# A recurrence in guessed chunks: growth term folded into the cross product, FFN and value work spread over the guess moves, the last polar products re-associated, the check of the guesses done on rows

## The chip, the cores and the metric

The kernel runs on one core of a Trainium2 chip. The metric is the time of one execution in device microseconds (us). Three runs of the kernel before took 126.68, 126.90 and 127.23 us, median 126.9. One execution was recorded with a profile; its trace covers a span of 125.0 us.

## The reference

The input x has 8 batches of 512 time steps of 128 channels. `xn` is its layernorm. All is float32.

```python
def polar_orthogonal(W, iters=12):
    X = W / (jnp.linalg.norm(W) + 1e-08)
    # 12 times: X = 1.5 * X - 0.5 * (X @ X.T @ X)
O_lh, O_rh = polar_orthogonal(W_lh), polar_orthogonal(W_rh)
q, v = xn @ Wq.T, xn @ Wv.T
def step(h, q_t):                       # over the 512 time steps, one after the other
    h_new = rms(h @ O_lh.T + q_t @ O_rh.T)
    return h_new, h_new
attn = (qs * v) @ Wc.T                  # qs: the 512 states h_new
real = xn @ cos(theta + theta_noise)
imag = xn @ sin(phi + phi_noise)
out = x + attn + sqrt(real * real + imag * imag)
```

## The kernel before

**Tiling.** The 8 sequences of 512 steps are cut into 128 chunks of 32 steps, and the 128 partitions hold one chunk each, so that one product serves the same step of all chunks. A chunk's start state is the end of the chunk ahead of it, which isn't known at first. The kernel guesses the start states, runs the chunks from step 4 to their end (the first pass, states only), takes the ends as the start states of the following chunks, and runs all 32 steps again with outputs (the second pass). Then it checks that the ends of the second pass agree with the guesses; a flag that all engines read tells whether another pass is needed. In the profiled execution none was.

**Stages of the span.** 0 to 6 us: loads and the first products. 6 to 27.3: twelve polar iterations for both matrices, and beside them layernorm (statistics on VectorE, the normalised tiles XN on GpSimd in fours, L327). 27.3 to 33.5: the products of the results (M, MT, OL, NT, O2, G; L945 to L960) and four "hops" (L972 to L982) that make the guessed start state. Then the first pass in 14 "moves" of two steps each (m = 0 to 13, the guess moves, each with its new state W written by VectorE at L756), to about 73; the second pass in 16 moves (m = 14 to 29) to 120.6; the check and the end to 125.0.

**A polar iteration** is per matrix: GRAM = XᵀX (TensorE, L921, from PX), PP = 1.5 I − 0.5 GRAM (VectorE, L624), NEXT = X·PP (L936) and NEXTT = its transpose (L938), copied by ScalarE to PX (L422) and PXT (L425). After the last GRAM only the transposes are made (L945, copied by VectorE at L644 as OT), then OL (L947), M = OTᵀ·WQ (L951, copy L646) and MT (L952); then four transposes of XN tiles (L914), and NT (L956), which takes M's copy.

**A guess move** keeps the state W unnormalised (VectorE, L756), beside the sum of its squares (ScalarE, SQE, L474) and the root r of that (L455). TensorE transposes W (L995), VectorE copies it (WT, L699), TensorE forms Y and P from it (L1056, L1057). The norm of the coming state needs three sums over a row: |Y|² (ScalarE, SQY, L511), |u|² of the input's part u (VectorE, SQU, L744) and the cross sum of W and a product of u (VectorE, SQM to CROSS, L730). GROWN = r²|u|²/C (VectorE, L722) is the start value of the cross sum:

```python
dve.tensor_scalar(GROWN[:, :], SSU[:, j // 2:j // 2 + 1], SSE[:, m % 2:m % 2 + 1], 1.0 / C,
                  ALU.mult, ALU.mult).then_inc(grown_ready, 1)
```

ScalarE takes the root RT of the whole (L515, waits for CROSS and SQY), and VectorE makes W from it (L756). UZ holds the input parts of two steps; TensorE makes them (L1004, L1007, L1008, waiting behind Y and P in its queue) and ScalarE copies them (L482).

**Side work in a move.** TensorE works in program order, so what stands in its queue ahead of the next transpose or Y delays it. Such work: transposes of XN (L914), value products (L1025, four to a bank; eight banks are copied whole to VT, the last of them by VectorE at L801 in move 10), and the FFN products, one of 256 columns after the other (L1017, four for a unit of two steps; FFN_A puts unit 0 into move 12 and unit 1 into move 13). A unit goes on to ScalarE (FSQ, squares of 512 columns, L493), GpSimd (FS, the sum, L336), ScalarE (FR, the root, L500) and GpSimd (XF, plus x, L341).

**From the first pass to the second.** After W(13): its sum of squares, DIAG = I/r (VectorE, L708), the product EDGE (L989, W times DIAG: the normalised ends, transposed), copied by VectorE (L695); REND (ScalarE, L460), its shift by a chunk (L993) and RSTART (L464). Y(14) takes EDGE, and WMID (L715) takes RSTART.

**The end.** OUT (VectorE, L774) is stored by queue SP (L263) in nine stores. The check forms DIAG from the last state's root, the normalised ends by a product (L1092), their copy (L827), the difference to the guesses (L829), its square (L832), a product that sums over the channels and takes off the allowed size (L1095, L1097), a comparison with a sum (L834) and the FLAG (L837). VectorE and SP wait until all stores have landed (SP: L267) before they load FLAG and branch.

## Time and profile before

| what | value |
|---|---|
| three runs, median | 126.9 us (126.68 to 127.23) |
| span of the profiled execution | 125.0 us |
| TensorE (PE) busy | 114.3 us, 91% of the span |
| weight loads (PEld) busy | 90.3 us |
| VectorE (DVE) busy | 88.4 us, 71% |
| ScalarE (ACT) busy | 82.1 us, 66% |
| GpSimd (POOL) busy | 67.6 us, 54% |
| first pass, 35.9 to 73.0 us | TensorE busy 34.98 us of 37.10 |
| second pass, 73.0 to 120.6 us | TensorE busy 44.99 us of 47.60 |
| granted clock of TensorE | 1.00 in every stage to 120.6, 0.90 in the rest |

The profiled execution's own time is not given beside its span. The median of the runs is 1.9 us longer than the span, and that lies around it. Busy shares are averages over stages with different limits: a busy TensorE can still be waiting in places for the one operand that comes last. A row of the timeline gives the start, the duration, the engine, the line, the operation, and in brackets the idle time ahead of it with what ended it. Ends of products on TensorE are modelled; starts on one queue show its pace.

### The profile page before, as it was taken

The page shows a single profiled execution, that of the slowest core. Times are in us where ns is not written, and L with a number is a line of the kernel's source. Part 1 is how long each engine was busy: PE and PEld are TensorE (multiplying, and loading weights), DVE is VectorE, ACT ScalarE, POOL GpSimd, SP SyncE. Part 2 cuts the span into 40 slices and gives each one's busy share as a digit, 9 for nine tenths or more (in the row PEclk, how much of TensorE's full clock was granted, in tenths as well). Part 3 has the DMA queues.
Part 4 walks back from the last instruction along what each step waited for, and adds up shares of the span by engine and source line. Part 5 has one row for each costly group of instructions (what it writes and reads, how often), then busy time and mean ns, then how long its engine had stood idle before and what let it go on. Part 6 is the DMA issues. An engine that isn't in the chain of part 4 may idle for free.

```text
span 125.0 us, 2658 instructions
## 1 busy us (share of the span) xinstructions
PE 114.3 (91%) x699; PEld 90.3 (72%) x699; DVE 88.4 (71%) x386; ACT 82.1 (66%) x308; POOL 67.6 (54%) x112
## 2 busy tenths in 40 slices
PE   6989999989998989899979999899999999998761
PEld 6988888879995867667857887666767676775640
DVE  4356777676567877777776657787887888788761
ACT  4145656687468888997869767667777766776410
POOL 6434988777027365400000229877777878777510
PEclk9999999999999999999999999999999999999998
DMA  3985000000000000000000000020202112020211
GB/s 101 276 277 207 3 0 8 0 0 0 5 0 0 0 0 3 0 5 0 0 0 3 0 5 3 3 84 0 84 0 84 39 56 84 0 84 0 84 47 45
DMA packets 3343, 4.96 MB, mean 40 GB/s; under 512 B 448, under 2 KB 1344, under 8 KB 3328
## 3 DMA queue, kind: packets, MB, share of 16 engines
q1 hardware_dynamic: 3024, 4.46, 10.7%
q0 software_dynamic: 160, 0.26, 0.7%
q8 instruction: 6, 0.10, 0.3%
q14 instruction: 9, 0.07, 0.2%
q10 hardware_dynamic: 144, 0.07, 0.2%
HBM read 2.69 MB, written 2.10 MB: 38 GB/s over the span
## 4 chain that ended last, share of the span: by engine, by line
PE 74%; DVE 10%; issue 6%; ACT 4%; POOL 3%; DVEq 1%; ACTq 0%
PE bank L1037 10%; PE bank L1017 10%; PE bank L1056 8%; PE bank L921 6%; PE bank L936 6%; PE bank L995 5%; PE bank L938 4%; PE bank L1025 4%; PE bank L1057 4%; PE bank L1004 3%; PE bank L914 2%; PE bank L1076 2%; PE bank L873 2%; DVE W L756 2%; PE bank L1008 2%
## 5 line engine op out<-in xcount | busy, mean ns | idle before, releaser
L327 POOL TENSOR_SCALAR XN<-X,MV,RSTD 128x128 f32<-128x128 f32 x32 | 25.0, 796 | 15.4 <-DVE RSTD L614 15.4
L336 POOL TENSOR_TENSOR FS<-FSQ 128x256 f32<-128x256 f32 x16 | 11.7, 728 | 22.3 <-DVE DIAG L708 19.8
L1017 PE MATMUL bank<-CS,XNT 128*128 128x256 f32 x64 | 16.5, 380 | 0.0
L1037 PE MATMUL bank<-WCT,PV 128*128 128x128 f32 x64 | 14.7, 311 | 1.1 <-DVE OUT L774 0.4
L474 ACT ACTIVATE SQE<-W 128x129 f32<-128x129 f32 x30 | 9.4, 313 | 7.6 <-DVE W L756 7.3
L1056 PE MATMUL bank<-PXT,WT 128*128 128x128 f32 x58 | 13.9, 321 | 0.5 <-DVE WT L699 0.5
L1056 PEld LDWEIGHTS bank<-PXT,WT 128*128 128x128 f32 x58 | 8.6, 188 | 6.8 <-DVE WT L699 5.3
L1037 PEld LDWEIGHTS bank<-WCT,PV 128*128 128x128 f32 x64 | 9.5, 188 | 5.3 <-issue 1.9
L756 DVE SCALAR_TENSOR_TENSOR W<-UZ,RT,bank 128x129 f32<-128x129 f32 x30 | 10.5, 350 | 3.7 <-ACT RT L515 2.8
L774 DVE SCALAR_TENSOR_TENSOR OUT<-bank,RINV,XF 128x128 f32<-128x128 f32 x32 | 11.1, 348 | 2.5 <-PE bank L1037 1.0
L367 POOL TENSOR_TENSOR PV<-VT,WT 128x128 f32<-128x128 f32 x16 | 7.3, 458 | 9.1 <-issue 8.8
L1017 PEld LDWEIGHTS bank<-CS,XNT 128*128 128x128 f32 x64 | 11.6, 201 | 0.8
L995 PE MATMUL bank<-IDENT,W 128*128 128x128 f32 x29 | 9.2, 317 | 2.8 <-DVE W L756 2.5
L341 POOL TENSOR_TENSOR XF<-X,FR 128x256 f32<-128x256 f32 x16 | 11.6, 726 | 0.0
L699 DVE COPY WT<-bank 128x128 f32<-128x128 f32 x28 | 8.2, 292 | 4.3 <-PE bank L995 4.1
L1057 PE MATMUL bank<-O2T,WT 128*128 128x128 f32 x58 | 11.2, 275 | 0.0
L624 DVE SCALAR_TENSOR_TENSOR PP<-bank,IDENT 128x128 f32<-128x128 f32 x22 | 6.4, 292 | 6.4 <-PE bank L921 5.1
L995 PEld LDWEIGHTS bank<-IDENT,W 128*128 128x128 f32 x29 | 4.0, 139 | 9.4 <-DVE W L756 9.2
L750 DVE SCALAR_TENSOR_TENSOR bank<-UZ,RT,bank 128x128 f32<-128x128 f32 x29 | 10.2, 351 | 0.6
L422 ACT COPY PX<-bank 128x128 f32<-128x128 f32 x20 | 5.3, 266 | 7.6 <-PE bank L936 7.6
L936 PE MATMUL bank<-PP,PXT 128*128 128x128 f32 x44 | 9.2, 290 | 0.9 <-DVE PP L624 0.3
L1004 PE MATMUL bank<-MNT,XNT 128*128 128x256 f32 x32 | 9.6, 380 | 0.0
(187 smaller groups left out, 289.6 us busy)
## 6 DMA issues: line engine op xcount, KB each, us to landing
X<-in_L_attn_x_dram SPq DMA_DIRECT2D x8, 256.0 KB, 5.9
out_dram<-OUT SPq DMA_DIRECT2D x7, 256.0 KB, 2.0
out_dram<-OUT SPq DMA_DIRECT2D x2, 128.0 KB, 2.1
WP<-in_L_attn_W_rh_dram ACTq DMA_DIRECT2D x1, 64.0 KB, 2.0
WP<-in_L_attn_W_lh_dram SPq DMA_DIRECT2D x1, 64.0 KB, 2.2
ANG<-in_L_ffn_theta_dram POOLq DMA_DIRECT2D x1, 64.0 KB, 3.7
WV<-in_L_attn_Wv_dram SPq DMA_DIRECT2D x1, 64.0 KB, 3.4
ANG<-in_L_ffn_phi_dram POOLq DMA_DIRECT2D x1, 64.0 KB, 3.5
```

The costliest lines, as they stand in the source:

```text
L327: pool.tensor_scalar(XN[:, t, :], X[:, t, :], MV[:, t, 0:1], RSTD[:, t:t + 1], ALU.subtract, ALU.mult).then_inc(S["xn_done"], 1)
L336: pool.tensor_tensor(FS[:, f % 2, :, :], FSQ[:, f % 2, :, 0:P], FSQ[:, f % 2, :, P:2 * P], ALU.add).then_inc(S["ffn_sum"], 1)
L341: pool.tensor_tensor(XF[:, 2 * f:2 * f + 2, :], X[:, 2 * f:2 * f + 2, :], FR[:, f % 2, :, :], ALU.add).then_inc(S["xf_done"], 1)
L756: dve.scalar_tensor_tensor(out=W[:, 0:E], in0=UZ[:, uz(j + 1), 0:E], scalar=RT[:, j:j + 1], in1=PB[:, 0:E], op0=ALU.mult, op1=ALU.add).the ...
L774: dve.scalar_tensor_tensor(out=OUT[:, j, :], in0=OUT_BANKS[j % 3], scalar=RINV[:, j:j + 1], in1=XF[:, j, :], op0=ALU.mult, op1=ALU.add).th ...
L936: pe.matmul(NEXT[m][:, 0:P], PXT[it % 2][m][:, :], PP[m][:, :], start=True, stop=True).then_inc(S["next_done"], 1)
L995: pe.transpose(TB[:, 0:P], W[:, 0:P], IDENT[:, :]).then_inc(t_done, 1)
L1004: pe.matmul(b[:, 0:2 * P], XNT[:, tile(2 * q)], MNT[:, 0:2, :].rearrange("p a c -> p (a c)"), start=True, stop=True)
L1017: last = pe.matmul(FB[:, i * 2 * P:(i + 1) * 2 * P], XNT[:, tile(2 * f + i)], CS[:, :], start=True, stop=True)
L1037: pe.matmul(OUT_BANKS[j % 3], PV[:, j % 4, :], WCT[:, :], start=True, stop=True).then_inc(S["y_done"], 1)
L1056: pe.matmul(YB[:, 0:P], stationary(m), OT[0][:, :], start=True, stop=True).then_inc(y1_done, 1)
L1057: pe.matmul(PB[:, 0:P], stationary(m), O2T[:, :], start=True, stop=True).then_inc(y2_done, 1)
```

## The change

The change has five parts.

1. **Growth term.** GROWN and its wait are gone. SQU writes |u|² into a spare column E of UZ's fourth row, the state keeps its root r in column E of W, and the cross sum runs over 130 columns in place of 128: its last term is r·|u|², times r by the instruction's scale. The order SQU, then CROSS, is now the same in every guess move.
2. **FFN and value products spread.** The FFN units 0 and 1 are cut into quarters of 128 columns (two instructions each) that stand in moves 1, 3, 5, 7 (unit 0), 9, 10, 11, 12 (unit 1), with FSQ of unit 0 in move 8 and of unit 1 in move 13. The copy of the last value bank is halved over moves 10 and 11.
3. **Polar order.** An iteration's products come in the order NEXT0, NEXT1, NEXTT0, NEXTT1. In the last iteration the second matrix's GRAM is formed from its transpose (the left Gram product X·Xᵀ, in place of XᵀX), and M = PP·(Xᵀ-side times WQ): A = x_t times WQ is formed at once after that GRAM and copied by ScalarE (XWQ), and M and MT are products of PP1 and XWQ. The transpose OT of the second matrix and its copy are gone.
4. **Work between engines.** DIAG (at the end of the first pass) and the clip of ANG move from VectorE to GpSimd; GpSimd forms FS of both early units behind DIAG. SIZE2 is gone.
5. **Check in row form.** The guesses are kept as GUESSED (VectorE, from W(13), ahead of EDGE's copy). In the last move the difference to them is formed on the unnormalised rows (DIFF), squared and summed by ScalarE, compared by VectorE (SAME, ahead of the last OUT), and one product with one column counts the rows; FLAG follows. The wait for the stores stands behind the load of FLAG and the branch.

```diff
+    NEXTS = [(0, 1)] * (POLAR_ITERS - 2) + [(0,)]
+    NEXTTS = [(0, 1)] * (POLAR_ITERS - 2) + [(1, 0)]
...
-    FFN_A = {m: m - 12 for m in range(GUESSES - 2, GUESSES + 14)}
-    V7_COPIED = 10
+    FFN_EARLY = 2
+    FFN_OF = {m: m - 12 for m in range(GUESSES - 1, GUESSES + 14)}
+    FFN_SQUARED = {8: 0, **FFN_OF}
+    QUARTERS_A = {1: (0, 0), 3: (0, 1), 5: (0, 2), 7: (0, 3), 10: (1, 1), 11: (1, 2), 12: (1, 3)}
+    QUARTERS_B = {9: (1, 0)}
+    V7_COPIED = {10: 0, 11: 1}
...
-            sp.wait_ge(S["stored"], 16 * len(STORES))
...
             sp.end_ifs()
+            sp.wait_ge(S["stored"], 16 * len(STORES))
...
+                if i == 3:
+                    pool.wait_ge(S["turn_c"], 3)
+                    pool.tensor_scalar(ANG[:, :, :], ANG[:, :, :], SIN_MAX, -SIN_MAX, ALU.min,
+                                       ALU.max).then_inc(S["turn_d"], 1)
+            pool.wait_ge(S["ident_ready"], 2)
+            pool.wait_ge(einv_ready, 1)
+            pool.tensor_scalar(DIAG[:, :], IDENT[:, :], EINV[:, 0:1], None, ALU.mult).then_inc(diag_ready, 1)
+            for f in range(FFN_EARLY):
+                ffn_sum(f)
...
+            act.wait_ge(S["a_done"], 1)
+            act.copy(XWQ[:, :], NEXT[1][:, 0:P]).then_inc(S["a_copied"], 1)
...
+            act.wait_ge(S["diff_done"], 1)
+            act.activation(DIFF2[:, :], DIFF[:, :], ACT.Square, accum_out=SSD[:, 0:1]).then_inc(S["ssd_ready"], 1)
...
-            def grown(m, j):
...
-                dve.tensor_scalar(GROWN[:, :], SSU[:, j // 2:j // 2 + 1], SSE[:, m % 2:m % 2 + 1], 1.0 / C,
-                                  ALU.mult, ALU.mult).then_inc(grown_ready, 1)
-            def cross(m, j):
-                dve.wait_ge(S["uz_copied"], m + 1)
                 dve.wait_ge(r_ready, m + 1)
-                dve.wait_ge(grown_ready, m)
-                dve.tensor_tensor_reduce(out=SQM[:, 0:P], in0=W[:, 0:P], in1=UZ[:, uz(j) + 3, 0:P],
-                                         scale=norm_of(m), scalar=GROWN[:, 0:1], op0=ALU.mult, op1=ALU.add,
+                dve.tensor_tensor_reduce(out=SQM[:, 0:E + 1], in0=W[:, 0:E + 1], in1=UZ[:, uz(j) + 3, 0:E + 1],
+                                         scale=norm_of(m), scalar=0.0, op0=ALU.mult, op1=ALU.add,
                                          accum_out=CROSS[:, 0:1]).then_inc(cross_ready, 1)
...
-                                         accum_out=SSU[:, j // 2:j // 2 + 1]).then_inc(ssu_ready, 1)
+                                         accum_out=UZ[:, uz(j) + 3, E:E + 1]).then_inc(ssu_ready, 1)
...
+            def guess_kept():
+                dve.tensor_scalar(GUESSED[:, :], W[:, 0:P], EINV[:, 0:1], None, ALU.mult).then_inc(S["guessed"], 1)
+            def guess_missed():
+                dve.scalar_tensor_tensor(out=DIFF[:, :], in0=W[:, 0:P], scalar=RINV[:, STEPS - 3:STEPS - 2],
+                                         in1=GUESSED[:, :], op0=ALU.mult,
+                                         op1=ALU.subtract).then_inc(S["diff_done"], 1)
+            def rows_compared():
...
+                dve.scalar_tensor_tensor(out=SAME[:, :], in0=SSG[:, :], scalar=TOL * TOL, in1=SSD[:, :],
+                                         op0=ALU.mult, op1=ALU.is_ge).then_inc(S["same_row"], 1)
...
-                    if m - 1 in ROWS_AT:
-                        entry_squared(m, j)
-                    grown(m, j)
+                    entry_squared(m, j)
                     cross(m, j)
                 if ends_pass(m + 1):
-                    end_prepared(m)
+                    inverses_of_entry(m)
                 second(m, j)
                 end(m, j)
...
-                elif m + 1 < GUESSES:
-                    entry_squared(m + 1, j + 2)
-                if m == V7_COPIED:
+                if m in V7_COPIED:
+                    half = V7_COPIED[m]
                     dve.wait_ge(S["v7_done"], 2)
-                    dve.tensor_copy(VT[:, (BATCHES - 1) * BANK:], VB[BATCHES - 1][:, :]).then_inc(S["v7_copied"], 1)
+                    dve.tensor_copy(VT[:, (BATCHES - 1) * BANK + half * 2 * P:(BATCHES - 1) * BANK + (half + 1) * 2 * P],
+                                    VB[BATCHES - 1][:, half * 2 * P:(half + 1) * 2 * P]).then_inc(S["v7_copied"], 1)
+                if m + 1 == GUESSES:
+                    guess_kept()
                 transposed(m + 1)
...
-                    dve.wait_ge(S["rinv_done"], STEPS // 2 - 1)
-                    dve.tensor_scalar(DIAG[:, :], IDENT[:, :], RINV[:, STEPS - 3:STEPS - 2], None,
-                                      ALU.mult).then_inc(diag_ready, 1)
+                    guess_missed()
                 inverses(m, j)
                 written(j)
+            rows_compared()
             written(STEPS - 1)
 
-            dve.wait_ge(t_done, LAST + 1)
-            dve.tensor_copy(edge_new(EDGE[CHECK % 2]), ends(TB[:, 0:P])).then_inc(S["edges"], 1)
...
             dve.wait_ge(S["same_tot"], 1)
...
-            dve.tensor_scalar(FLAG[:, 0:1], SAME[:, :], P - 0.5, None, ALU.is_lt).then_inc(S["flag_ready"], 1)
-            dve.wait_ge(S["stored"], 16 * len(STORES))
+            dve.tensor_scalar(FLAG[:, 0:1], YB[0:1, 0:1], B * (NCHUNK - 1) - 0.5, None,
+                              ALU.is_lt).then_inc(S["flag_ready"], 1)
...
-                                  stop=True).then_inc(S["gram_done"], 1)
+                        if m in NEXTS[it - 1]:
+                            pe.wait_ge(S["px_copied"], it * 2 + m - 1)
+                            pe.matmul(GRAM[m][:, 0:P], PX[m][:, :], PX[m][:, :], start=True,
+                                      stop=True).then_inc(S["gram_done"], 1)
+                        else:
+                            x_t = PXT[it % 2][m]
+                            pe.wait_ge(pxt_copied[m], it + 1)
+                            pe.matmul(GRAM[m][:, 0:P], x_t[:, :], x_t[:, :], start=True,
+                                      stop=True).then_inc(S["gram_done"], 1)
+                            pe.matmul(NEXT[m][:, 0:P], x_t[:, :], WQ[:, :], start=True,
+                                      stop=True).then_inc(S["a_done"], 1)
...
                 if it < POLAR_ITERS - 1:
-                    for m in range(2):
+                    for m in NEXTS[it]:
                         pe.wait_ge(pxt_copied[m], it + 1)
                         pe.wait_ge(S["pp_done"], it * 2 + m + 1)
                         pe.matmul(NEXT[m][:, 0:P], PXT[it % 2][m][:, :], PP[m][:, :], start=True,
                                   stop=True).then_inc(S["next_done"], 1)
+                    for m in NEXTTS[it]:
+                        pe.wait_ge(pxt_copied[m], it + 1)
+                        pe.wait_ge(S["pp_done"], it * 2 + m + 1)
                         pe.matmul(NEXTT[m][:, 0:P], PP[m][:, :], PXT[it % 2][m][:, :], start=True,
                                   stop=True).then_inc(S["nextt_done"], 1)
-            for m in (1, 0):
-                pe.wait_ge(pxt_copied[m], POLAR_ITERS)
-                pe.wait_ge(S["pp_done"], (POLAR_ITERS - 1) * 2 + m + 1)
-                pe.matmul(NEXTT[m][:, 0:P], PP[m][:, :], PXT[(POLAR_ITERS - 1) % 2][m][:, :], start=True,
-                          stop=True).then_inc(S["nextt_done"], 1)
+            pe.wait_ge(pxt_copied[0], POLAR_ITERS)
+            pe.wait_ge(S["pp_done"], POLAR_ITERS * 2 - 1)
+            pe.matmul(NEXTT[0][:, 0:P], PP[0][:, :], PXT[(POLAR_ITERS - 1) % 2][0][:, :], start=True,
+                      stop=True).then_inc(S["nextt_done"], 1)
+            pe.wait_ge(S["a_copied"], 1)
+            pe.wait_ge(S["pp_done"], POLAR_ITERS * 2)
+            pe.matmul(GRAM[1][:, 0:P], PP[1][:, :], XWQ[:, :], start=True, stop=True).then_inc(S["m_done"], 1)
             pe.matmul(NEXT[0][:, 0:P], PXT[(POLAR_ITERS - 1) % 2][0][:, :], PP[0][:, :], start=True,
                       stop=True).then_inc(S["ol_done"], 1)
-            pe.wait_ge(pxt_copied[1], POLAR_ITERS + 1)
-            pe.matmul(GRAM[1][:, 0:P], OT[1][:, :], WQ[:, :], start=True, stop=True).then_inc(S["m_done"], 1)
-            pe.matmul(GRAM[0][:, 0:P], WQ[:, :], OT[1][:, :], start=True, stop=True).then_inc(S["mt_done"], 1)
+            pe.matmul(GRAM[0][:, 0:P], XWQ[:, :], PP[1][:, :], start=True, stop=True).then_inc(S["mt_done"], 1)
...
+            def ffn_quarter(f, i):
+                if f == 0 and i == 0:
+                    pe.wait_ge(S["cs_done"], 1)
+                elif i == 0:
+                    pe.wait_ge(S["ffn_sq"], f)
+                last = pe.matmul(FB[:, i * P:(i + 1) * P], XNT[:, tile(2 * f + i // 2)],
+                                 CS[:, i % 2 * P:(i % 2 + 1) * P], start=True, stop=True)
+                if i == 3:
+                    last.then_inc(S["ffn_done"], 1)
...
-            pe.wait_ge(wt_ready, LAST + 1)
-            pe.wait_ge(diag_ready, CHECK + 1)
-            pe.matmul(TB[:, 0:P], W[:, 0:P], DIAG[:, :], start=True, stop=True).then_inc(t_done, 1)
-            pe.matmul(YB[0:1, 0:P], MINUS_TOL2[:, :], SIZE2[:, :], start=True, stop=False)
-            pe.wait_ge(S["diff2_done"], 1)
-            pe.matmul(YB[0:1, 0:P], ONES[:, 0:1], DIFF2[:, :], start=False, stop=True).then_inc(S["same_tot"], 1)
+            pe.wait_ge(S["same_row"], 1)
+            pe.matmul(YB[0:1, 0:1], SAME[:, :], FOLLOWED[:, :], start=True, stop=True).then_inc(S["same_tot"], 1)
```

Row orders around three places follow, as the program has them. First TensorE at the end of the polar iterations, before (bank0 and bank1 are GRAM, bank4 and bank5 the transposes NEXTT, PX0/PX1 and PXT the two matrices and their transposes):

```order
L921 MATMUL bank0<-PX0 128x128
L921 MATMUL bank1<-PX1 128x128
L945 MATMUL bank5<-PXT1_1,PP1 128x128
L945 MATMUL bank4<-PXT0_1,PP0 128x128
L947 MATMUL bank2<-PP0,PXT0_1 128x128
L951 MATMUL bank1<-WQ,PXT1_0 128x128
L952 MATMUL bank0<-PXT1_0,WQ 128x128
L914 MATMUL bank6<-IDENT,XN 128x128 x4
L956 MATMUL bank1<-PXT0_0,M 128x128
```

The same place after the change:

```order
L940 MATMUL bank0<-PX0 128x128
L945 MATMUL bank1<-PXT1_1 128x128
L947 MATMUL bank3<-WQ,PXT1_1 128x128
L973 MATMUL bank4<-PXT0_1,PP0 128x128
L977 MATMUL bank1<-XWQ,PP1 128x128
L978 MATMUL bank2<-PP0,PXT0_1 128x128
L980 MATMUL bank0<-PP1,XWQ 128x128
L932 MATMUL bank6<-IDENT,XN 128x128 x4
L984 MATMUL bank1<-PXT0_0,M 128x128
```

M (bank1) comes from XWQ and PP1 in the fourth row behind GRAM of the first matrix, OL stands between M and MT, and no row reads the copied transpose PXT1_0 any more.

VectorE in guess move 5, from the copy of the transposed state to the new state W, before:

```order
L699 COPY WT1<-bank2 128x128
L744 ISA SQU,SSU<-UZ 128x129
L744 ISA SSU 128x1
L722 TENSOR_SCALAR GROWN<-SSU,SSE 128x1
L730 ISA SQM,CROSS<-W,UZ,GROWN,RT 128x128
L730 ISA CROSS 128x1
L750 SCALAR_TENSOR_TENSOR bank1<-UZ,RT,bank1 128x128
L756 SCALAR_TENSOR_TENSOR W<-UZ,RT,bank1 128x129
```

and after:

```order
L714 COPY WT1<-bank2 128x128
L748 ISA SQU,UZ<-UZ 128x129
L748 ISA UZ 128x1
L734 ISA SQM,CROSS<-W,UZ 128x130
L734 ISA CROSS 128x1
L754 SCALAR_TENSOR_TENSOR bank1<-UZ,W,bank1 128x128
L760 SCALAR_TENSOR_TENSOR W<-UZ,RT,bank1 128x129
```

The row between the sum of |u|² and the cross sum is gone, and the cross sum reads 130 columns.

TensorE from the end of guess move 12's state to Y of the second pass (CS are the FFN's cosines and sines, XNT the normalised tiles, EDGE0 the normalised ends), before:

```order
L995 MATMUL bank2<-IDENT,W 128x128
L1025 MATMUL bank4<-XNT,WVT 128x256
L1056 MATMUL bank0<-PXT0_0,WT1 128x128
L1057 MATMUL bank1<-O2T,WT1 128x128
L1004 MATMUL bank7<-MNT,XNT 128x256
L1007 MATMUL bank7<-MNT,XNT 128x128
L1008 MATMUL bank7<-MNT,XNT 128x128
L1017 MATMUL bank5<-CS,XNT 128x256 x2
L1025 MATMUL bank4<-XNT,WVT 128x256
L989 MATMUL bank2<-DIAG,W 128x128
L993 MATMUL bank6<-REND,SHIFTED 128x1
L1056 MATMUL bank0<-PXT0_0,EDGE0 128x128
```

and after:

```order
L1023 MATMUL bank2<-IDENT,W 128x128
L1060 MATMUL bank4<-XNT,WVT 128x256
L1091 MATMUL bank0<-PXT0_0,WT1 128x128
L1092 MATMUL bank1<-O2T,WT1 128x128
L1032 MATMUL bank7<-MNT,XNT 128x256
L1035 MATMUL bank7<-MNT,XNT 128x128
L1036 MATMUL bank7<-MNT,XNT 128x128
L1060 MATMUL bank4<-XNT,WVT 128x256
L1017 MATMUL bank2<-DIAG,W 128x128
L1021 MATMUL bank6<-REND,SHIFTED 128x1
L1091 MATMUL bank0<-PXT0_0,EDGE0 128x128
```

The four FFN instructions of 256 columns ahead of the value product and EDGE's product (L989, after: L1017) are gone from here; their quarters stand in earlier moves.

## Rows read from the trace of the kernel before

**Rows 1.** Head of the page.
```profile
span 125.0 us, 2658 instructions
```

**Rows 2.** Windows: stretch, length, PE, PEld, DVE, ACT, POOL busy, clock, DMA, GB/s.
```profile
35.90:73.00 37.10, 34.98 (x212) 27.55 (x210) 26.33 (x126) 29.96 (x109) 10.12 (x13) 1.00 0.00 1
...
120.60:125.00 4.40, 0.96 (x7) 0.25 (x5) 1.55 (x7) 0.00 (x0) 0.00 (x0) 0.90 0.12 35
```

**Rows 3.** Timeline, end of the polar iterations: start, duration, instruction, idle before.
```profile
26.50 0.69 DVE L624 SCALAR_TENSOR_TENSOR PP<-bank,IDENT 128x128 f32<-128x128 f32 x2 [0.49 <-PE bank L921]
...
27.89 0.48 DVE L644 COPY PXT<-bank 128x128 f32<-128x128 f32 x2
...
28.22 0.49 PE L951 MATMUL bank<-WQ,PXT 128*128 128x128 f32 x2
...
29.20 0.44 PE L956 MATMUL bank<-PXT,M 128*128 128x128 f32 x2
```

**Rows 4.** Chain of waits: start, duration, what.
```profile
28.93 0.44 PE bank L914 x4
...
68.47 0.87 PE bank L1017 x4
...
120.75 0.35 DVE OUT L774
```

**Rows 5.** Timeline, guess move 5.
```profile
48.15 3.13 POOL L327 TENSOR_SCALAR XN<-X,MV,RSTD 128x128 f32<-128x128 f32 x4 [2.25 <-DVE RSTD L614]
...
48.59 0.28 DVE L744 CUSTOM_DVE_ANT_0 SQU<-UZ 128x129 f32<-128x129 f32 x1
...
48.99 0.21 DVE L722 TENSOR_SCALAR GROWN<-SSU,SSE 128x1 f32<-128x1 f32 x1
...
49.26 0.28 ACT L511 ACTIVATE SQY<-bank 128x128 f32<-128x128 f32 x1 [0.15 <-PE bank L1056]
...
49.38 0.41 DVE L730 CUSTOM_DVE_ANT_0 SQM<-W,UZ,GROWN 128x128 f32<-128x128 f32 x1 [0.17 <-DVE GROWN L722]
49.43 0.19 ACT L511 ACTIVATION_READ_ACCUMULATOR SQY<-bank 128x1 f32 x1
...
49.89 0.29 ACT L515 ACTIVATE RT<-SSY,CROSS 128x1 f32<-128x1 f32 x1 [0.27 <-DVE CROSS L730]
...
50.29 0.35 DVE L756 SCALAR_TENSOR_TENSOR W<-UZ,RT,bank 128x129 f32<-128x129 f32 x1 [0.22 <-ACT RT L515]
```

**Rows 6.** VectorE's timeline over the first pass.
```profile
39.54 0.35 DVE L756 SCALAR_TENSOR_TENSOR W<-UZ,RT,bank 128x129 f32<-128x129 f32 x1 [0.22 <-ACT RT L515]
...
54.16 0.41 DVE L730 CUSTOM_DVE_ANT_0 SQM<-W,UZ,GROWN 128x128 f32<-128x128 f32 x1 [0.17 <-DVE GROWN L722]
...
55.25 0.35 DVE L756 SCALAR_TENSOR_TENSOR W<-UZ,RT,bank 128x129 f32<-128x129 f32 x1 [0.21 <-ACT RT L515]
...
62.77 0.35 DVE L756 SCALAR_TENSOR_TENSOR W<-UZ,RT,bank 128x129 f32<-128x129 f32 x1 [0.27 <-ACT RT L515]
...
63.50 0.69 DVE L801 COPY VT<-bank 128x512 f32<-128x512 f32 x1
...
71.26 0.35 DVE L756 SCALAR_TENSOR_TENSOR W<-UZ,RT,bank 128x129 f32<-128x129 f32 x1
...
75.06 0.35 DVE L756 SCALAR_TENSOR_TENSOR W<-UZ,RT,bank 128x129 f32<-128x129 f32 x1
```

**Rows 7.** Timeline, from the first pass to the second.
```profile
72.08 0.29 ACT L460 ACTIVATE REND<-SSE,EINV 128x1 f32<-128x1 f32 x1
...
72.98 0.28 DVE L695 COPY EDGE<-bank 128x120 f32<-128x120 f32 x1 [1.37 <-PE bank L989]
...
73.62 0.59 ACT L493 ACTIVATE FSQ<-bank 128x512 f32<-128x512 f32 x1
```

**Rows 8.** Timeline, end.
```profile
122.73 0.14 DVE L837 TENSOR_SCALAR FLAG<-SAME 1x1 int32<-1x1 f32 x1
```

**Rows 9.** Waits of SP's queue: us in total, times, longest.
```profile
SPq L267 <- DMA out_dram<-OUT: 0.7, 1, 0.7
```

165 lines of the change are left out of this document (77 added, 88 removed).

## The prediction

> **What bounds the kernel now.** I began with the head of the page: the span is 125.0 us [rows 1], the median of the three runs 126.9, and what lies around the span, 1.9 us, I take as unchanged; every term below is a piece of the span, and the sum is taken off the median. Then the windows by stage. In the first pass TensorE is busy 34.98 us of 37.10 at a granted clock of 1.00, and GpSimd only 10.12 [rows 2]. So this stage has little free room on TensorE, but what costs time in it is read from the waits, not from the 94%. VectorE's timeline gives the pace: each move ends in a W. From W at 50.29 [rows 5] to W at 55.25 [rows 6] two moves take 4.96 us, 2.48 each. I call that the floor of a move with the present work. From 39.54 to 62.77 nine moves take 23.23 [rows 6], 0.91 more than nine floors; from 62.77 to 71.26 three moves take 8.49, 1.05 more than three; from 71.26 to 75.06 one W to the next takes 3.80, 1.32 more than one floor. These three excesses, the end of the polar part and the end of the kernel are the places that the change touches. The sixteen moves of the second pass keep their instructions, and enter with nothing.
>
> **Polar end.** M starts at 28.22, behind the copies of the transposes that VectorE begins at 27.89; those come after PP, written from 26.50 to 27.19 [rows 3]. In the new order M needs only PP1 (27.19) and XWQ. XWQ's copy is one ScalarE operation on 128x128 from a bank, for which the square of such a bank, 0.28, is the nearest row [rows 5]; its product stands right behind the last GRAM, so that the copy lies beside PP. With one semaphore step M starts near 27.25, 0.97 earlier. What follows hangs on NT, which starts at 29.20, 0.98 behind M [rows 3]. In the new order M, OL and MT and four transposes stand ahead of NT in TensorE's queue. Four such transposes take 0.44 [rows 4], so 0.11 for an instruction and 0.22 for a product of two: 3 x 0.22 + 0.44 = 1.10. NT starts near 28.35: **−0.85**. Bounds: −1.05 if XWQ and the left Gram product are ready earlier than PP1 now, −0.5 if XWQ's copy comes 0.35 late behind a table load or a root on ScalarE. The new order of NEXT and NEXTT in the eleven iterations before moves no product from one side of a wait to the other, and enters with 0 (at best −0.2).
>
> **Growth term.** In move 5, the root RT starts at 49.89, 0.10 behind the end of the cross sum SQM (49.38 + 0.41); SQY, the other operand, is read out at 49.62 (49.43 + 0.19) [rows 5]. GROWN started at 48.99 and held SQM back to 49.38. Without it SQM starts near 48.99, ends at 49.40, and SQY is last: RT near 49.66, 0.23 earlier. Two more of 128 columns are nothing beside 0.41. VectorE has this order in moves 1 to 5 only; five such gains would be 1.15, but the nine moves from the W of move 1 to that of move 10 have 0.91 over the floor. I take **−0.9**; bounds 0 and −1.15. From move 6 on SQU, which was made a move ahead, now stands behind the copy of WT where GROWN was: SQU with its read-out takes 0.40 (48.59 to 48.99), GROWN held 0.39 until SQM's start [rows 5]. So SQM moves by 0 to 0.2; in move 7 it ends at 54.57 and W starts at 55.25 [rows 6]; RT, 0.40 ahead of W as in move 5 [rows 5], starts at 54.85. Even 0.2 later the cross sum is in time, with 0.08 left: cost nothing, and if that cover is gone some 0.1 a move over eight moves, which is part of the second rival.
>
> **FFN and value work.** The four instructions of an FFN unit take 0.87 in TensorE's queue [rows 4], and they stand in moves 12 and 13 ahead of the next transpose. Two moves with them and move 10 with VectorE's copy of 512 columns (0.69, at 63.50, ahead of WT's copy [rows 6]) make the 1.05 over the floor. Halves of the copy (some 0.4) fit under TensorE's transpose, which VectorE waits for anyway: −0.51 of the 1.05; the unit in move 12 goes: −0.53. Together **−1.05**. The quarters are two instructions of 128 columns, 0.22 each. In moves 1, 3, 5, 7, 10, 11 and 12 they stand where TensorE runs out of work while RT and W are made (49.89 to 50.64 in move 5 [rows 5]), so they cost nothing; without that cover each costs 0.22, 1.5 in all. In move 9 the quarter stands elsewhere: **+0.1** (0 to 0.22).
>
> **From the first pass to the second.** After W(13) at 71.26 the unit of 0.87 stands ahead of EDGE's product, and EDGE is copied only at 72.98, 1.72 behind W [rows 7]. Without it, EDGE could be copied 0.9 behind W, but REND, on ScalarE at 72.08 to 72.37, then holds TensorE's queue by its one-column product ahead of Y. So Y moves from 73.26, the end of EDGE's copy, to about 72.65. GUESSED is one more VectorE operation ahead of EDGE's copy, 0.28 by the copy of EDGE [rows 7] to 0.35 by W [rows 5]; it lies under TensorE's product. Behind Y, WMID and its square wait on ScalarE for FSQ (0.59, from 73.62 [rows 7]), which stays. I take **−0.5**: bounds −0.2, if FSQ comes in front, and −0.8. DIAG on GpSimd is priced between 0.28 (the VectorE copy above) and 0.78, a quarter of the 3.13 of four XN tiles [rows 5]; the value product that runs then covers 0.44 of it [rows 4], and the rest is in the bounds. GpSimd enters the second pass with one FS less ahead of it: **−0.1**.
>
> **The end.** FLAG starts at 122.73 and is written at 122.87 [rows 8], by a chain of copy, difference, square, product and comparison behind the last state's product. In the new form only the one-column product and FLAG follow the last OUT, which starts at 120.75 and ends at 121.10 [rows 4]: FLAG near 121.25. The last store doesn't move: SP waits 0.7 for it behind FLAG's load [rows 9], so it lands near 123.6. Now 1.4 us of loading FLAG, branching and ending follow that, to 125.0 [rows 1]. With the wait behind the branch, the load and the branch lie under the store, since FLAG is 2.3 ahead of it. No row splits the 1.4; I leave a third of it, some 0.45 to 0.5, for the end of the program: **−0.9** (bounds −0.4 and −1.1, with 1.0 and 0.3 left).
>
> **Sum.** −0.85 − 0.9 − 1.05 + 0.1 − 0.5 − 0.1 − 0.9 = −4.2. The span becomes 120.8, the time 126.9 − 4.2 = **122.7 us**, with a range of its own of 122.0 to 123.3.
>
> **The rivals.** *More of everything*: the outer bounds of polar end, growth term, handover, end, and −0.2 on GpSimd add −0.2 − 0.25 − 0.3 − 0.2 − 0.1 to it: 121.6. *The growth term gives nothing*: the moves are held by TensorE's 94% [rows 2] or the late SQU, and the 0.9 stays: 123.6. For it speaks that 0.08 us only is left; against it that RT is released by the cross sum in move 5 [rows 5]. *The handover gives nothing*: GUESSED and EDGE's copy wait on VectorE while GpSimd makes DIAG and FS, or FSQ comes first: 122.7 + 0.5 = 123.2. Against the first of these speak two rows: SQM, with two operands from SBUF, takes 0.41 at 49.38 beside GpSimd's XN (48.15 to 51.28) and 0.41 at 54.16 [rows 5, 6]. The Trainium skill has a rule by which it would go this way ("SBUF — State Buffer", section "SBUF: two separate sides"): VectorE and GpSimd share a pair of ports as an exclusive lock, and the loser stands still for the whole instruction. The two equal durations do not bear it out for this operation. *Slower*: TensorE's clock falls to the lower of its two levels. The place is the handover, where the FFN unit that filled TensorE's queue is gone. A move has 34.98/37.10 x 2.48 = 2.34 us of TensorE's work [rows 2]; at half the clock it takes as much again. One such move gives 125.0, two 127.4, and from two on the gain is spent; with three it is 129.7. Against it: the clock is 1.00 through the whole first pass, and 0.90 only at the end, where TensorE works 0.96 us of 4.40 [rows 2]. The Trainium skill ("TensorE: Matmul & The Clock Gate", section "Why this matters for your kernels") says that idle gaps between bursts of products put the clock back; of these runs only the end shows something of it.
>
> **How the numbers follow.** Chances: the forecast 0.58, more of everything 0.12, the growth term for nothing 0.12, the handover for nothing 0.12, the clock 0.05, and 0.01 for guesses that the new comparison finds wrong, which would add another pass as long as the second. The range of 121.5 to 124.2 holds the first four, with two misses together at its upper end. A measurement of this kernel can tell about 0.5% from no change, 0.6 us. The first four are faster, 0.92 with what of the clock's case stays small; two slow moves are within 0.5% (0.03 with an unseen sum of small losses), and more of them or another pass make 0.05.
>
> **What would show it.** Each step has its mark: M near 27.25 and NT near 28.35; W at intervals of 2.48 in moves 1 to 13 with RT released by SQY; Y of the second pass 1.4 behind W(13); FLAG near 121.25 and the last store unmoved. It would be wrong if XWQ's copy came behind a table load, if a quarter delayed a transpose in each of its moves, or if what follows the last store doesn't shrink when the wait is moved.

## The result and the profile after

The changed kernel took 122.43 us in the median of four runs (121.91 to 122.70), the kernel before 127.0 in runs beside it. The ratio is 0.964, with a 95% interval of 0.9617 to 0.9663: 3.6% faster, some 4.6 us. The forecast was 122.7. The profiled execution, with 121.91 the fastest of the four, lies around a span of

```profile
span 120.0 us, 2657 instructions
```

so 1.9 us lie outside the span, as before [rows 1], and 5.0 us of span are to be placed. I cut both traces at the same instructions and subtracted. The "forecast" column is the term of the sum (the quarter of move 9, +0.1, stands ahead of W of move 10); the span is given to a tenth, so the last row carries 0.05.

| stretch | before | after | difference | forecast |
|---|---|---|---|---|
| start to the first PP behind a GRAM | 5.97 | 5.66 | −0.31 | 0 |
| that PP to the last pair of PP | 20.53 | 20.28 | −0.25 | 0 |
| last pair of PP to NT | 2.70 | 1.97 | −0.73 | −0.85 |
| NT to W of move 0 | 7.02 | 6.97 | −0.05 | 0 |
| W of move 0 to W of move 10 | 26.55 | 25.62 | −0.93 | −0.8 |
| W of move 10 to W of move 13 | 8.49 | 7.37 | −1.12 | −1.05 |
| W of move 13 to W of move 14 | 3.80 | 3.35 | −0.45 | −0.5 |
| W of move 14 to W of move 29 | 43.30 | 43.90 | +0.60 | −0.1 |
| W of move 29 to the last OUT | 2.39 | 2.40 | 0 | 0 |
| last OUT to the end | 4.25 | 2.48 | −1.77 | −0.9 |

The sum came out, but not each term: the second pass became longer, and the end gave twice what was forecast.

**The start** is chance. The same four instructions of the first GRAM began at 3.91 in both executions and took 0.98 us before and 0.67 after (timeline of the kernel before, then after):

```profile
3.91 0.98 PE L893 MATMUL bank<-WP 128*128 128x128 f32 x4
```

```profile
3.91 0.67 PE L911 MATMUL bank<-WP 128*128 128x128 f32 x4
```

In the traces TensorE's clock is recorded at full speed from 4.68 us on before and from 4.03 on after. In three other executions below it was 4.64, 6.27 and 7.13, and the third pair of PP, at 7.67 in this one, came at 7.95, 8.21 and 8.61. Two further executions of the changed kernel reached the first PP behind a GRAM at 6.15 and 6.14, later than the 5.97 of the kernel before. This is the spread of a few tenths between the runs of one kernel; times of single executions below carry it, stretches behind it don't.

**Polar end.** The timeline shows XWQ's copy beginning beside PP, M right behind its end, and NT 1.21 behind M:

```profile
25.94 0.51 DVE L642 SCALAR_TENSOR_TENSOR PP<-bank,IDENT 128x128 f32<-128x128 f32 x2 [0.61 <-PE bank L940]
...
26.38 0.27 ACT L455 COPY XWQ<-bank 128x128 f32<-128x128 f32 x1 [0.38 <-PE bank L947]
...
26.70 0.49 PE L977 MATMUL bank<-XWQ,PP 128*128 128x128 f32 x2
...
27.91 0.39 PE L984 MATMUL bank<-PXT,M 128*128 128x128 f32 x2
```

The pair of PP is done at 26.45, XWQ at 26.65, and M starts at 26.70: it waited for XWQ. From PP's start to M it is 0.76 in place of 1.72 [rows 3], 0.96 less where 0.97 was forecast; NT came 1.21 behind M where 1.10 was forecast. So 0.73 in all.

**A guess move** (move 5, timeline): CROSS is done by 47.24 (the read-out that follows SQM), and RT starts at 47.61, right behind the read-out of SQY:

```profile
46.88 0.35 DVE L734 CUSTOM_DVE_ANT_0 SQM<-W,UZ 128x130 f32<-128x130 f32 x1
...
47.39 0.19 ACT L527 ACTIVATION_READ_ACCUMULATOR SQY<-bank 128x1 f32 x1
...
47.61 0.29 ACT L531 ACTIVATE RT<-SSY,CROSS 128x1 f32<-128x1 f32 x1
...
48.01 0.35 DVE L760 SCALAR_TENSOR_TENSOR W<-UZ,RT,bank 128x129 f32<-128x129 f32 x1 [0.22 <-ACT RT L531]
```

That is the change of releaser that was forecast [rows 5]: W comes 2.44 behind the W of move 4, where it took 2.68. The cross sum itself takes 0.35 over 130 columns, where it took 0.41 over 128 with GROWN as its start value. Moves 1, 2, 3 and 5 became 0.19 to 0.26 shorter, move 4 only 0.03 (2.67): there a copy of a value bank and a root stand on ScalarE ahead of SQY.

In the window of the first pass TensorE is busy 35.70 us of 36.00 (34.98 of 37.10 before [rows 2]), at a granted clock of 1.00:

```profile
35.00:71.00 36.00, 35.70 (x236) 29.12 (x235) 25.28 (x118) 30.94 (x114) 11.35 (x15) 1.00 0.01 1
```

VectorE's timeline of the first pass, the W of moves 0, 10, 13 and 14 (beside [rows 6]):

```profile
34.88 0.35 DVE L760 SCALAR_TENSOR_TENSOR W<-UZ,RT,bank 128x129 f32<-128x129 f32 x1
...
60.50 0.35 DVE L760 SCALAR_TENSOR_TENSOR W<-UZ,RT,bank 128x129 f32<-128x129 f32 x1 [0.26 <-ACT RT L531]
...
67.87 0.35 DVE L760 SCALAR_TENSOR_TENSOR W<-UZ,RT,bank 128x129 f32<-128x129 f32 x1 [0.22 <-ACT RT L531]
...
71.22 0.35 DVE L760 SCALAR_TENSOR_TENSOR W<-UZ,RT,bank 128x129 f32<-128x129 f32 x1
```

**From the first pass to the second**, EDGE is copied 0.96 behind W (1.72 before [rows 7]), and Y of the second pass starts 1.44 behind it. GUESSED took 0.47, beside GpSimd's FS:

```profile
67.99 0.73 POOL L345 TENSOR_TENSOR FS<-FSQ 128x256 f32<-128x256 f32 x1
...
68.33 0.47 DVE L767 TENSOR_SCALAR GUESSED<-W,EINV 128x128 f32<-128x128 f32 x1
...
68.83 0.28 DVE L710 COPY EDGE<-bank 128x120 f32<-128x120 f32 x1
...
69.31 0.47 PE L1091 MATMUL bank<-PXT,EDGE 128*128 128x128 f32 x2
```

**The second pass** has two moves out of step, and there VectorE idles ahead of WMID; "issue" as the cause means that it waited for nothing that the profile shows:

```profile
76.29 0.35 DVE L727 SCALAR_TENSOR_TENSOR WMID<-UZ,RT,bank 128x129 f32<-128x129 f32 x1 [0.23 <-issue]
...
97.48 0.35 DVE L760 SCALAR_TENSOR_TENSOR W<-UZ,RT,bank 128x129 f32<-128x129 f32 x1
...
99.58 0.35 DVE L727 SCALAR_TENSOR_TENSOR WMID<-UZ,RT,bank 128x129 f32<-128x129 f32 x1 [0.36 <-issue]
...
100.70 0.35 DVE L760 SCALAR_TENSOR_TENSOR W<-UZ,RT,bank 128x129 f32<-128x129 f32 x1
```

From the W of move 23 to that of move 24 it is 3.22, from 15 to 16 3.33 (3.07 before); the other moves take 2.87 as before.

**The end**: FLAG is written 0.40 behind the start of the last OUT (2.12 before [rows 4, 8]), and SP's wait for the last store stands behind its branch (line 106, timeline and SP's waits):

```profile
117.52 0.35 DVE L799 SCALAR_TENSOR_TENSOR OUT<-bank,RINV,XF 128x128 f32<-128x128 f32 x1 [0.36 <-PE bank L1072]
117.78 0.14 DVE L854 TENSOR_SCALAR FLAG<-bank 1x1 int32<-1x1 f32 x1
```

```profile
SPq L106 <- DMA out_dram<-OUT: 0.5, 1, 0.5
```

### The profile page after: what moved, and what is told of

Read it like the earlier page. It is cut to its first block, busy times and chain, and to the rows that moved or that the text cites. A ratio compares the mean times of both kernels' runs of the same rounds, so it can differ in the third digit from the quotient of the medians.

```text
span 120.0 us, 2657 instructions
## 1 busy us (share of the span) xinstructions
PE 111.4 (93%) x701; PEld 89.4 (74%) x701; DVE 84.4 (70%) x370; ACT 82.8 (69%) x310; POOL 68.5 (57%) x113
## 4 chain that ended last, share of the span: by engine, by line
PE 84%; DVE 5%; issue 4%; POOL 3%; ACT 1%; DVEq 0%; ACTq 0%
PE bank L1072 10%; PE bank L1091 10%; PE bank L1052 9%; PE bank L962 6%; PE bank L1032 6%; PE bank L1060 6%; PE bank L1023 5%; PE bank L1092 5%; PE bank L967 4%; PE bank L1036 3%; PE bank L932 3%; PE bank L940 3%; PE bank L1035 3%; PE bank L1111 3%; PE bank L891 2%
## 5 line engine op out<-in xcount | busy, mean ns | idle before, releaser
L1052 PE MATMUL bank<-CS,XNT 128*128 128x256 f32 x56 | 14.5, 382 | 0.0
L361 POOL TENSOR_SCALAR DIAG<-IDENT,EINV 128x128 f32<-128x128 f32 x1 | 0.6, 607 | 18.0 <-DVE EINV L720 18.0
L1052 PEld LDWEIGHTS bank<-CS,XNT 128*128 128x128 f32 x56 | 10.3, 204 | 0.8
L642 DVE SCALAR_TENSOR_TENSOR PP<-bank,IDENT 128x128 f32<-128x128 f32 x22 | 5.7, 292 | 6.7 <-PE bank L940 6.7
L1060 PE MATMUL bank<-XNT,WVT 128*128 128x256 f32 x32 | 9.4, 380 | 0.0
L437 ACT COPY PX<-bank 128x128 f32<-128x128 f32 x19 | 4.7, 266 | 6.7 <-PE bank L962 6.7
```

The lines of the kernel that those rows point to most:

```text
L1052: last = pe.matmul(FB[:, i * 2 * P:(i + 1) * 2 * P], XNT[:, tile(2 * f + i)], CS[:, :], start=True, stop=True)
L1060: pe.matmul(VB[b][:, half * 2 * P:(half + 1) * 2 * P], WVT[:, :], XNT[:, i * 2 * P:(i + 1) * 2 * P], start=True, stop=True).then_inc(S["v_ ...
```

## The experiments

All were built from the changed kernel. Ratios are to the kernel before, with a 95% interval; what is said of a stretch is from the traces.

**The changed kernel again.**

> The changed kernel unaltered, for comparison on one chip. In its first profile two moves of the second pass were longer than the 2.87 us of the others: from the W of move 15 to that of move 16 3.33, from move 23 to move 24 3.22, each with VectorE idle ahead of WMID for 0.23 and 0.36 us with no wait that the profile shows. Theory: these come from a place in VectorE's program, 128 instructions apart, so both intervals return within 0.02. Rival: they are chance of one execution (a transfer, another queue), so they vanish or stand in other moves. Time 122.4, and spans of 120.0 to 120.8 in either case.

122.41 us, ratio 0.9625 (0.9598 to 0.9651). The intervals were 3.33 and 3.22 once more, and the second pass 43.91. They are no chance of one execution.

**Seven idle instructions at the start of VectorE's program.**

```diff
+            for i in range(7):
+                dve.memset(IDLE[:, i:i + 1], 0.0)
             dve.wait_ge(S["wp_loaded"], 2 * 16)
```

> Seven small VectorE instructions that nobody needs are added near the start, while VectorE waits for the loads, so that everything behind them stands seven places later in VectorE's program. Theory of the program place: the instruction that was held up is now the copy of WT, which waits for TensorE anyway; the intervals of moves 16 and 24 become 3.07 and 2.87, the time 0.6 us less than that of the changed kernel (ratio to it 0.995). Rival (another queue or a transfer holds WMID up): intervals 3.33 and 3.22 stay, the time is the same within 0.2.

122.13 us, ratio 0.9602 (0.9575 to 0.9629). The moves took 3.01 and 2.87, the second pass 43.25: 0.66 less for seven instructions that do nothing. The time fell by less, 0.28, of which the start may have taken some: in the profiled execution full clock was recorded from 7.13 only, and the third pair of PP came 0.40 later than in the run before. So the place in the program is shown by the stage, and the total is unclear by this run; hence the next version of it, below.

**The growth term back.**

```diff
-                    entry_squared(m, j)
+                    if m - 1 in ROWS_AT:
+                        entry_squared(m, j)
+                    grown(m, j)
                     cross(m, j)
...
+                elif m + 1 < GUESSES:
+                    entry_squared(m + 1, j + 2)
```

> The growth term undone alone: GROWN between SQU and the cross sum, cross sum over 128 columns, SQU a move ahead from move 6 on; all else as changed. Theory of the prediction: moves 2, 3 and 5 take 2.68 in place of 2.44 to 2.49, and the stretch from the W of move 0 to that of move 10 grows by 0.9. Rival (the moves are held by TensorE's queue, the growth term gives nothing): that stretch stays at 25.62 within 0.2. VectorE's program gets some 13 instructions longer, so the held-up places of the second pass move as well; by the theory of the program place that takes up to 0.6 off there, and the sum is then +0.3 to +0.9; read by stage.

123.98 us, ratio 0.9755 (0.9729 to 0.9781), 1.57 over the changed kernel. W of moves 0, 10, 11 and 12:

```profile
35.16 0.35 DVE L768 SCALAR_TENSOR_TENSOR W<-UZ,RT,bank 128x129 f32<-128x129 f32 x1
...
62.05 0.35 DVE L768 SCALAR_TENSOR_TENSOR W<-UZ,RT,bank 128x129 f32<-128x129 f32 x1 [0.26 <-ACT RT L533]
...
64.77 0.35 DVE L768 SCALAR_TENSOR_TENSOR W<-UZ,RT,bank 128x129 f32<-128x129 f32 x1 [0.22 <-ACT RT L533]
...
67.50 0.35 DVE L768 SCALAR_TENSOR_TENSOR W<-UZ,RT,bank 128x129 f32<-128x129 f32 x1 [0.22 <-ACT RT L533]
```

Moves 2, 3 and 5 took 2.68 again. From move 0 to 10 it is 26.89, 1.27 more; 0.37 of that is in move 4 alone (3.04), which takes 2.70 in the kernel before and 2.67 in the changed one. There GROWN came late:

```profile
45.58 0.21 DVE L735 TENSOR_SCALAR GROWN<-SSU,SSE 128x1 f32<-128x1 f32 x1 [0.47 <-DVE SSU L756]
```

Among VectorE's records in the trace, its sequencer's included and counted from 0, this is number 191; the two WMID that idled in the changed kernel are 319 and 447, so each is 128 behind the last. The hold-up of the second pass stands in move 4 here, and what is left for the growth term is 0.9, as large as its term.

Moves 11 and 12, each with half of the bank's copy, took 2.72 and 2.73 in place of 2.44 and 2.49, so the two halves cost 0.52, where the whole copy cost 0.51. VectorE's rows behind the W of move 10 show why, first of this run, then of the changed kernel:

```profile
62.56 0.30 DVE L756 CUSTOM_DVE_ANT_0 SQU<-UZ 128x129 f32<-128x129 f32 x1 [0.16 <-ACT UZ L500]
...
62.78 0.42 DVE L835 COPY VT<-bank 128x256 f32<-128x256 f32 x1
63.11 0.28 DVE L716 COPY WT<-bank 128x128 f32<-128x128 f32 x1
```

```profile
60.76 0.42 DVE L823 COPY VT<-bank 128x256 f32<-128x256 f32 x1
61.27 0.29 DVE L714 COPY WT<-bank 128x128 f32<-128x128 f32 x1
```

The edit also puts SQU a move ahead again, as in the kernel before, and there it waits for ScalarE's UZ ahead of the bank's copy: that copy starts 0.73 behind W and WT's copy 1.06, in the changed kernel 0.26 and 0.77. In move 5 of the changed kernel, without a copy of the bank, WT's copy comes 0.77 behind W too. GROWN stands behind WT's copy and can't delay it. So what hides the copy is the place of SQU behind WT's copy; the run undoes both at once.

The handover took 3.60 in place of 3.34, since WMID of move 14, number 319 here, idled 0.51 in place of 0.16: the hold-up again. Number 447 is a wait of the sequencer ahead of an OUT here, and the second pass took 43.23. The rival "the growth term gives nothing" falls.

**The wait for the stores ahead of FLAG's load.**

```diff
+            sp.wait_ge(S["stored"], 16 * len(STORES))
             sp.wait_ge(S["flag_ready"], 1)
...
             sp.end_ifs()
-            sp.wait_ge(S["stored"], 16 * len(STORES))
```

> The wait for the stores put back ahead of the load of FLAG on SP and VectorE; the check of the guesses stays in row form. The prediction gave 0.9 for the end of the kernel; measured from the start of the last OUT to the end of the span it was 4.25 before and 2.48 after, 1.77 less. Theory: moving the wait gave about 1 us of it, so the stretch becomes 3.4 to 3.6 here (load, branch and end of 1.4 behind the landing at about 2.1 after the start of OUT). Rival 1: the wait gave all of it, 4.2. Rival 2: the wait gave nothing, since the check's form brought FLAG forward, 2.5.

The same wait was put back on VectorE (its line is not shown). 124.09 us, ratio 0.9755 (0.9722 to 0.9788). The span is 122.4, the last OUT starts at 118.03, so the end takes 4.4, though FLAG comes as early as in the changed kernel:

```profile
118.03 0.35 DVE L799 SCALAR_TENSOR_TENSOR OUT<-bank,RINV,XF 128x128 f32<-128x128 f32 x1 [0.37 <-PE bank L1073]
118.30 0.14 DVE L854 TENSOR_SCALAR FLAG<-bank 1x1 int32<-1x1 f32 x1
```

```profile
SPq L278 <- DMA out_dram<-OUT: 1.8, 1, 1.8
```

The first rival holds: with the wait in its old place the early FLAG is worth nothing. The last store landed 2.60 behind OUT here, 2.85 before the change and 2.13 in the changed kernel. Without what goes beyond 2.13 an estimate of the end is 3.9 here and 3.5 before, so the reading stands.

**FLAG late, with the wait behind the branch.**

```diff
+            for i in range(5):
+                if i:
+                    dve.wait_ge(S["late"], i)
+                dve.tensor_copy((GUESSED, W)[i % 2][:, 0:P], (W, GUESSED)[i % 2][:, 0:P]).then_inc(S["late"], 1)
+            dve.wait_ge(S["late"], 5)
             dve.tensor_scalar(FLAG[:, 0:1], YB[0:1, 0:1], B * (NCHUNK - 1) - 0.5, None,
```

> Five copies between W and GUESSED, each waiting for the one before, are put on VectorE between the one-column product and FLAG, so that FLAG comes about as late behind the last OUT as before the change (written 2.1 us after the start of OUT, 0.40 in the changed kernel); the wait for the stores stays behind the branch. With the wait ahead of the load (run before this) the end took 4.39 from the start of OUT, as before the change, although FLAG was early. Theory: load, branch and drain of VectorE take 1.6 behind FLAG, so the early FLAG is needed as well: the stretch becomes 4.0 to 4.2, and each of the two edits gives nothing without the other. Rival: the wait behind the branch gives most of it by itself, 3.0 or less.

123.88 us, ratio 0.9748 (0.9716 to 0.9779); the span is 122.0.

```profile
118.48 0.35 DVE L799 SCALAR_TENSOR_TENSOR OUT<-bank,RINV,XF 128x128 f32<-128x128 f32 x1 [0.36 <-PE bank L1077]
...
120.05 0.15 DVE L859 TENSOR_SCALAR FLAG<-bank 1x1 int32<-1x1 f32 x1
```

FLAG was written 1.72 behind OUT's start, 1.32 later than in the changed kernel and not quite as late as before the change (2.12), and the end took 3.5 in place of 2.5: of the delay 1.0 is passed on. The last store landed 2.74 behind OUT, and SP then waited 0.6 for the other engines, so the store does not set this end. Carried to 2.12 that makes 3.9, against 4.25. So the two edits work together: with the early FLAG alone 4.4, with the moved wait alone 3.5 to 3.9 (3.9 being an estimate), with both 2.5.

**M from the copied transpose.**

```diff
-    NEXTS = [(0, 1)] * (POLAR_ITERS - 2) + [(0,)]
+    NEXTS = [(0, 1)] * (POLAR_ITERS - 1)
...
-            act.copy(XWQ[:, :], NEXT[1][:, 0:P]).then_inc(S["a_copied"], 1)
...
+            for m in (1, 0):
...
+                pe.matmul(NEXTT[m][:, 0:P], PP[m][:, :], PXT[(POLAR_ITERS - 1) % 2][m][:, :], start=True,
+                          stop=True).then_inc(S["nextt_done"], 1)
...
-            pe.matmul(GRAM[1][:, 0:P], PP[1][:, :], XWQ[:, :], start=True, stop=True).then_inc(S["m_done"], 1)
+            pe.matmul(GRAM[1][:, 0:P], PXT[POLAR_ITERS % 2][1][:, :], WQ[:, :], start=True,
+                      stop=True).then_inc(S["m_done"], 1)
```

> M made again from the copied transpose of the second matrix and WQ, with the last GRAM from PX; the order of the products in the other iterations and all else as changed. In the traces M started 1.72 us behind the last PP before the change and 0.76 behind it after, NT 2.70 and 1.97. Theory of the prediction: M 1.7 behind PP's start again, NT 2.7, so the time is 0.7 to 0.85 longer than the changed kernel's. Rival: the new order of NEXT and NEXTT already brings the transposes forward, and M comes 1.2 behind PP, so that the time is 0.3 longer only.

123.55 us, ratio 0.9729 (0.9698 to 0.9759). Timeline:

```profile
27.05 0.52 DVE L640 SCALAR_TENSOR_TENSOR PP<-bank,IDENT 128x128 f32<-128x128 f32 x2 [0.66 <-PE bank L939]
...
28.56 0.49 PE L978 MATMUL bank<-WQ,PXT 128*128 128x128 f32 x2
...
29.54 0.44 PE L985 MATMUL bank<-PXT,M 128*128 128x128 f32 x2
```

M 1.51 behind PP's start, NT 2.49: 0.52 more than in the changed kernel, and W of move 0 comes 0.58 later behind PP. That lies between the theory (0.7) and the rival (0.3): the new order alone brings the transposes 0.2 forward. The time is longer by more than this stage; of the rest, 0.26 is the end (2.78), and the start varies.

**The old order in the other iterations.**

```diff
                         pe.matmul(NEXT[m][:, 0:P], PXT[it % 2][m][:, :], PP[m][:, :], start=True,
                                   stop=True).then_inc(S["next_done"], 1)
+                        if it < POLAR_ITERS - 2:
+                            pe.matmul(NEXTT[m][:, 0:P], PP[m][:, :], PXT[it % 2][m][:, :], start=True,
+                                      stop=True).then_inc(S["nextt_done"], 1)
-                    for m in NEXTTS[it]:
+                    for m in NEXTTS[it] if it == POLAR_ITERS - 2 else ():
```

> NEXT and NEXTT interleaved by matrix again in the first ten polar iterations (NEXT0, NEXTT0, NEXT1, NEXTT1); the last iteration and M as changed. The prediction gave the order 0; in the traces the two iterations with transposes of XN took 1.94 before and 1.83 after, the others 1.83 in both. Theory: those two take 1.94 again, 0.2 to 0.25 longer in all. Rival: the gain of these two came from elsewhere (VectorE's or ScalarE's work), 0.

123.04 us, ratio 0.9716 (0.9674 to 0.9759), which overlaps with that of the changed kernel beside it (0.9669, 0.9642 to 0.9696), so the time can't tell. The stage can. PP of four iterations on VectorE:

```profile
18.89 0.69 DVE L642 SCALAR_TENSOR_TENSOR PP<-bank,IDENT 128x128 f32<-128x128 f32 x2 [0.48 <-PE bank L940]
...
20.83 0.69 DVE L642 SCALAR_TENSOR_TENSOR PP<-bank,IDENT 128x128 f32<-128x128 f32 x2 [0.36 <-PE bank L940]
...
22.66 0.69 DVE L642 SCALAR_TENSOR_TENSOR PP<-bank,IDENT 128x128 f32<-128x128 f32 x2 [0.48 <-PE bank L940]
...
24.61 0.69 DVE L642 SCALAR_TENSOR_TENSOR PP<-bank,IDENT 128x128 f32<-128x128 f32 x2 [0.36 <-PE bank L940]
```

1.94, 1.83, 1.95: the two with transposes take 0.11 and 0.12 more, where the changed kernel beside it has 1.83 three times (19.16, 20.99, 22.82, 24.65). The theory holds for these two. The last pair of PP gains by the order as well: from its start to NT it is 2.14 here and 1.97 there, and from the third pair of PP to NT 20.63 and 20.25, 0.38 in all.

**FFN and value work back.**

```diff
-    QUARTERS_A = {1: (0, 0), 3: (0, 1), 5: (0, 2), 7: (0, 3), 10: (1, 1), 11: (1, 2), 12: (1, 3)}
-    QUARTERS_B = {9: (1, 0)}
-    V7_COPIED = {10: 0, 11: 1}
+    FFN_A = {12: 0, 13: 1}
+    V7_COPIED = 10
```

> FFN units 0 and 1 whole again in moves 12 and 13, the last value bank copied whole in move 10; all else as changed. Theory of the prediction: the moves from the W of 10 to 11 and of 12 to 13 take 3.0 in place of 2.44 (1.05 in all), from the W of 13 to that of 14 3.8 in place of 3.35 (0.45): 1.5 longer, about 123.9. Rival 1: without the growth term the unit of 0.87 partly fits under VectorE's work, 0.5 longer. Rival 2 for the handover: EDGE waits for GUESSED and GpSimd, not for the FFN unit, so it stays at 3.35. VectorE's program is one instruction shorter, so that WMID of moves 16 and 24 may escape its hold-up (up to 0.6 less in the second pass); read by stage.

123.66 us, ratio 0.9755 (0.9723 to 0.9788). W of moves 10 to 14:

```profile
60.69 0.35 DVE L759 SCALAR_TENSOR_TENSOR W<-UZ,RT,bank 128x129 f32<-128x129 f32 x1 [0.27 <-ACT RT L530]
...
63.22 0.35 DVE L759 SCALAR_TENSOR_TENSOR W<-UZ,RT,bank 128x129 f32<-128x129 f32 x1 [0.22 <-ACT RT L530]
...
65.71 0.35 DVE L759 SCALAR_TENSOR_TENSOR W<-UZ,RT,bank 128x129 f32<-128x129 f32 x1 [0.27 <-ACT RT L530]
...
68.61 0.35 DVE L759 SCALAR_TENSOR_TENSOR W<-UZ,RT,bank 128x129 f32<-128x129 f32 x1 [0.22 <-ACT RT L530]
...
72.52 0.35 DVE L759 SCALAR_TENSOR_TENSOR W<-UZ,RT,bank 128x129 f32<-128x129 f32 x1
```

Move 13 takes 2.90 (0.46 more) and the handover 3.91 (0.57 more), as the theory has it. But move 11 with the whole copy takes 2.53, 0.09 more and not 0.5. The second pass stayed at 43.94.

**FS of unit 0 ahead of DIAG.**

```diff
+            ffn_sum(0)
             pool.wait_ge(einv_ready, 1)
             pool.tensor_scalar(DIAG[:, :], IDENT[:, :], EINV[:, 0:1], None, ALU.mult).then_inc(diag_ready, 1)
-            for f in range(FFN_EARLY):
-                ffn_sum(f)
+            ffn_sum(1)
```

> FS of FFN unit 0 on GpSimd ahead of DIAG, so that GpSimd has nothing to do while VectorE makes GUESSED. In the trace after the change GUESSED took 0.47 us while FS ran beside it, where a scaling of 128x128 from and to SBUF took 0.28 before the change at the end of the second pass. Theory (one of the two holds the other up at SBUF): GUESSED takes 0.28 here; EDGE waits for TensorE's product, so that W of move 14 comes 0 to 0.1 earlier and the time is the same within 0.2. Rival: GUESSED takes 0.47 anyway, since the operation takes that long.

122.62 us, ratio 0.9658 (0.9631 to 0.9686). With GpSimd idle beside it GUESSED takes 0.29:

```profile
69.20 0.29 DVE L767 TENSOR_SCALAR GUESSED<-W,EINV 128x128 f32<-128x128 f32 x1
...
69.70 0.28 DVE L710 COPY EDGE<-bank 128x120 f32<-128x120 f32 x1 [0.21 <-PE bank L1017]
```

EDGE now waits 0.21 for TensorE's product, and the handover stays at 3.34. So FS held GUESSED up by 0.18, and it costs nothing here.

**The idle instructions in the guess moves.**

```diff
+    IDLE_AT = {5: (0,), 6: (1,), 7: (2,), 8: (3, 4), 9: (5, 6)}
...
                 end(m, j)
+                for i in IDLE_AT.get(m, ()):
+                    dve.memset(IDLE[:, i:i + 1], 0.0)
```

> The seven idle VectorE instructions stand in the guess moves 5 to 9, behind W, where VectorE waits for TensorE's transpose, in place of the start of the program. Theory of the program place: moves 16 and 24 take 3.0 and 2.87, the sixteen moves of the second pass 43.25 as in the run with the seven at the start, the guess moves keep their times within 0.05, and the time is 0.3 to 0.7 below the changed kernel's 122.4. Rival: seven idle instructions cost their own time in the guess moves (0.06 each, 0.4 in all), and the time is the changed kernel's within 0.2.

121.85 us, ratio 0.9593 (0.9568 to 0.9618). Guess moves as in the changed kernel, second pass 43.26. Then both on one chip:

> The changed kernel again, beside the version with the seven idle instructions in the guess moves on the same chip: 122.4.

> The version with seven idle VectorE instructions in the guess moves, timed beside the changed kernel on the same chip. Its second pass took 43.26 us in place of 43.91. Theory: 0.65 less, ratio to the changed kernel 0.995, for each execution besides the spread of 0.3 that the start brings. Rival: the idle instructions or another place in the program take it back, same within 0.2.

The changed kernel 122.64 (122.44 to 122.98), ratio 0.9669 (0.9642 to 0.9696); this version 121.76 (121.74 to 122.21), ratio 0.9601 (0.9575 to 0.9627). The intervals stand clear of each other: 0.7% faster than the changed kernel and 4% than the one before. Move 24 on VectorE's timeline has no idle time ahead of WMID any more:

```profile
97.67 0.35 DVE L762 SCALAR_TENSOR_TENSOR W<-UZ,RT,bank 128x129 f32<-128x129 f32 x1
...
99.41 0.35 DVE L729 SCALAR_TENSOR_TENSOR WMID<-UZ,RT,bank 128x129 f32<-128x129 f32 x1
...
100.53 0.35 DVE L762 SCALAR_TENSOR_TENSOR W<-UZ,RT,bank 128x129 f32<-128x129 f32 x1
```

## Why the prediction was right, and where it was not

**The time and the direction** came out, 122.4 for 122.7, and of the forecast's steps four held in the trace: M behind XWQ without the copied transpose, RT released by SQY in place of the cross sum, the FFN unit out of move 13 and out of the way of EDGE, and the end shortened behind the last store. Others missed, and the two largest misses go against each other, so that the total came within 0.3 is luck in part.

**"The sixteen moves of the second pass keep their instructions, and enter with nothing"**, and −0.1 for GpSimd. They keep their instructions, but not their places in VectorE's program. The WMID that idled are numbers 319 and 447 of VectorE's records, 128 apart. Before the change number 447 was a wait of the sequencer ahead of the copy of WT in move 23; it came 0.52 behind W where it comes 0.17 behind it in other moves, and the copy waited for TensorE until 0.77 anyway. Where such a step falls decides whether the kernel pays for it. The seven idle instructions moved it off WMID and took 0.66 away, in three runs. That is the whole +0.60.

**The end, −0.9 for −1.77.** The mechanism was right, its size not. What follows the landing of the last store went from 1.4 to 0.4 (1.4 and 0.45 to 0.5 in the forecast), which is 1.0 of the 1.77. The rest is the landing itself, which I took as fixed at 123.6, 2.85 behind the start of the last OUT; after the change it was 2.13 behind it. It does not follow the wait's place: in ten traces it is 2.12 to 2.14, with the wait in its old place 2.60, but also 2.39 (M from the copied transpose) and 2.74 (FLAG late) with the wait behind the branch, and in the four late ones one of the store's sixteen parts came 0.3 to 0.7 behind the others. In these four traces, and in no other, a transfer of 16 KB of kind "instruction" on queue 8 starts 0.29 to 0.30 behind OUT, just ahead of the store's issue at 0.38; in the other ten the nearest is 0.78 ahead of OUT or 2.41 behind it. Nor does the kernel's text alone set its time: in two traces of the version with idle instructions in the guess moves the last one stands 0.78 and 2.64 ahead of OUT. So a late landing goes with such a transfer beside the store. No run tried it by itself, and with one trace of the kernel before it stays open how often its store lands late, so 0.7 of the end's gain may be chance of one execution. And the term put the gain down to the moved wait, with the early FLAG as a condition in passing; the runs show that neither edit does it alone.

**The polar order at 0** gave 0.25, just beyond the "at best −0.2", in the two iterations where TensorE's transposes stand behind the GRAMs, and 0.38 in all by the run with the old order. So of **the products'** 0.73 (0.85 forecast; NT came 0.11 later behind M than the queue's count of 1.10) 0.17 belongs to the order. And that M came as early as forecast is luck in part: it was to wait for PP1, 0.69 behind the pair's start; PP1 was done 0.51 behind it, and M waited for XWQ until 0.71.

**"Halves of the copy fit under TensorE's transpose, −0.51"** is wrong in its cause. With SQU ahead of them the halves cost as much as the whole did; with SQU behind WT's copy the whole costs 0.09. The forecast counted SQU's new place as a possible cost only, but it is what hides the copy, so 0.4 of that term belongs to the growth term's edit. The stretch came out right since both edits were made. The quarter of move 9 cost nothing where 0.1 was forecast: from the W of move 9 to that of move 10 it is 2.57 in both kernels.

**The rivals.** "The growth term gives nothing" and "the handover gives nothing" are refuted by the runs that put each back (0.9; 0.57). The mechanism of the second one is there all the same: FS stretches GUESSED from 0.29 to 0.47. I had let two equal durations of SQM (0.41 [rows 5, 6]) speak against it. The Trainium skill's rule ("SBUF — State Buffer", section "SBUF: two separate sides") of an exclusive lock between VectorE and GpSimd agrees with GUESSED's 0.47 and 0.29, not with SQM's 0.41. In all twelve traces with FS beside it GUESSED ends 0.08 to 0.09 behind FS, whether it took 0.46, 0.47 or, in the run with the growth term back, 0.58. In the changed kernel EDGE waits for TensorE as long. The clock stayed at 1.00 through the handover, and no further pass ran.

## What to carry to other kernels

Costs of edits on one path don't add: moving a small operation that waits for another engine (SQU) behind the one on the path (WT's copy) made a second edit on the same engine (the halved copy) nearly needless, and an early flag and a moved wait were worth 1.0 together and little apart. Undo each alone before crediting it, and read from the rows what else the undoing brings back. When a repeated loop has one iteration out of step by the same amount in every run, with idle time that nothing releases, count the engine's instructions to it, and shift the program by a few before looking for a data cause. And cut the two traces at the same instructions even when the total fits: here misses of +0.6 and −0.9 stood behind a forecast that was 0.3 off.

## What the runs showed of the hardware

- VectorE was held up at places 128 instructions apart: ahead of records 319 and 447 it idled 0.23 and 0.36 us with nothing to wait for, and in the run with the growth term back record 191 cost 0.37. Record 63 shows no idle time. The list of transfers has eight of kind "instruction" on one queue with 0.07 MB together, some 8 KB each:

```profile
q14 instruction: 8, 0.07, 0.2%
```

  Two of them start at 76.95 and 100.25, 0.66 and 0.67 behind the start of the two WMID, when the hold-up is over; in the run with the growth term back one starts 0.68 behind record 191. That they are the cause was not tried by itself. The Trainium skill ("Runtime: NRT & Kernel Launch", section "Instruction fetch mechanics") describes engines that fetch their program in blocks of 256 instructions, with a cost per block that is mostly hidden; here the step is 128, and at record 447 its cost was hidden before the change and on the path after it.
- A one-operand scaling on VectorE (128x128, SBUF to SBUF) takes 0.29 alone and 0.46 to 0.58 beside a two-operand operation on GpSimd, with its end 0.08 to 0.09 behind the end of that one.
- The third pair of PP comes at 7.67 to 8.73 us in the fourteen traces, and never earlier where TensorE's clock was first recorded at full speed later (4.03 to 7.38 us).
- The last store landed 2.12 to 2.14 us behind OUT in ten traces and 2.39 to 2.85 in the four in which a transfer of 16 KB of kind "instruction" starts beside it.
